# A loop that begins with the first image's offsets, and products with v made on one engine

### What does this kernel compute?

```python
x = x + local_attention(gn(x))     # q, k, v, chans from a 3x3 average; 8 heads
x = x + deformable_conv(gn(x))     # 3x3, 4 groups, modulated

# local attention, per head and pixel, over the 3x3 neighbours n
out = sum_n softmax_n(q . k_n * scale) * v_n
g   = sigmoid(W2 @ relu(W1 @ chans + b1) + b2)
out = Wp @ (out * g + out) + bp

# deformable convolution: 9 taps, 4 groups
dy, dx, mask = conv3x3(x, w_om) + b_om          # 108 channels
v = bilinear(x, y + tap_y + dy, x + tap_x + dx) * sigmoid(mask)
out = relu(sum over taps, channels of w_dcn * v)
```

### What was edited?

In the attention VectorE makes all nine products with `v`, in the order of the neighbours, and then the product of the gate; before, it made seven of them and ScalarE and GpSimd the other two. GpSimd adds all four pairs; before, each of the two made two of these sums. The denominator is summed earlier, before the weights of neighbours 4 and 5 are spread. In the second block the first image's offsets are convolved, split and sent as a piece of their own (256 columns), and the loop starts with these; the convolution of the last two images moves into the loop's fourth image, the windows of groups 3 and 4 and the staging of three of the four sets of rows into its first. VectorE instead of GpSimd finishes the first piece of the row weights, which is one quarter smaller, and the selections of rows and of the first masks are issued as two halves of 64 output partitions. Cut to its core:

```diff
@@ -49,7 +49,7 @@
...
-LEAD = 3
+LEAD = 2
...
@@ -61,19 +61,25 @@
...
-YW = [2 * HW, 2 * HW, HW]
+YW, YP = [HW, 2 * HW, 2 * HW], [0, 1, 3]
...
-MASKS = [{0: (0, 0), 2: (0, 1), 4: (0, 2), 6: (0, 3), 8: (0, 4)}, {0: (0, 5), 2: (1, 0), 6: (1, 1), 8: (1, 2)},
-         {0: (1, 3), 2: (1, 4), 6: (1, 5), 8: (2, 0)}, {0: (2, 1), 2: (2, 2), 6: (2, 3), 8: (2, 4)},
-         {0: (2, 5), 2: (3, 0), 6: (3, 1), 8: (3, 2)}, {0: (3, 3), 2: (3, 4), 6: (3, 5)}, {}, {}]
-
-EARLY = 5
-PAIRS_AT = {(0, 1): (5, 4), (0, 2): (6, 4), (0, 3): (7, 4), (0, 4): (8, 4),
-            (1, 2): (9, 6), (1, 3): (10, 6), (1, 4): (11, 4), (1, 5): (12, 4),
-            (2, 2): (13, 6), (2, 3): (14, 6), (2, 4): (15, 4), (2, 5): (16, 4)}
-PARTS_AT = {(0, m + 1): (2, m) for m in range(5)} | {(1, m + 2): (3, m) for m in range(5)}
-FAR = 3
+MASKS = [{4: (0, 0), 5: (0, 1), 6: (0, 2), 8: (0, 3)}, {0: (0, 4), 2: (0, 5), 6: (1, 0), 8: (1, 1)},
+         {0: (1, 2), 2: (1, 3), 6: (1, 4), 8: (1, 5)}, {0: (2, 0), 2: (2, 1), 6: (2, 2), 8: (2, 3)},
+         {0: (2, 4), 2: (2, 5)}, {0: (3, 0), 2: (3, 1), 6: (3, 2), 8: (3, 3)}, {0: (3, 4), 2: (3, 5)}, {}]
+
+
+PIECES = [(0, 0, HW), (0, HW, BANK), (1, 0, BANK), (2, 0, BANK), (3, 0, BANK)]
+PIECE_OF = {0: 0, 1: 1, 2: 2, 4: 3, 6: 4}
+CONV_BANK = [4, 0, 6, 6, 4]
+EARLY = 3
+PAIRS_AT = {(0, m): (EARLY + m, 4) for m in range(6)} | {
+    (1, 2): (9, 6), (1, 3): (10, 6), (1, 4): (11, 4), (1, 5): (12, 4),
+    (2, 2): (13, 6), (2, 3): (14, 6), (2, 4): (15, 4), (2, 5): (16, 4)}
+PARTS_AT = {(0, m + 1): (2, m) for m in range(5)} | {(1, m + 2): (3, m) for m in range(5)} | {(4, m): (4, m) for m in range(5)}
+STAGE_AT = {(0, 0): 1, (0, 2): 2, (0, 7): 3}
+LAST_CONV = 3
+FAR = 5
...
@@ -346,13 +359,17 @@
                 sp.dma_start(x2seq[:, :].rearrange("c (j h n) -> c j h n", j=J, h=HALVES)[:, :, h, :],
                              images(x2)[h * C:(h + 1) * C]).then_inc(s_x2seq, 16)
 
-            for n in CONV:
-                sp.wait_ge(s_parts, n + 1)
-                for k in "yxm" if n else "ym":
-                    row = "myx".index(k)
-                    for i in range(3):
-                        sp.dma_start(stack[k][i * ND:(i + 1) * ND, n * BANK:(n + 1) * BANK],
-                                     parts[row * ND:(row + 1) * ND, n % 2, i]).then_inc(s_stack[k][n], 16)
+            for p, piece in enumerate(PIECES):
+                for i in range(3):
+                    sp.wait_ge(s_parts, 3 * p + i + 1)
+                    sp.dma_start(*sent("y", piece, i)).then_inc(s_stack["y"][p], 16)
+                for i in range(3):
+                    if p:
+                        sp.dma_start(*sent("x", piece, i)).then_inc(s_stack["x"][p], 16)
+                for i in range(3):
+                    if p:
+                        whole = (piece[0], 0, BANK)
+                        sp.dma_start(*sent("m", whole, i)).then_inc(s_stack["m"][p], 16)
...
@@ -399,16 +416,10 @@
                 nc.gpsimd.tensor_copy(halves[1][C:P, cols], dlog[C:P, cols]).then_inc(s_hib, 1)
 
             pool.wait_ge(s_hib, CHUNKS)
-            pool.wait_ge(s_ev, V_OUT)
-            for t in range(2):
-                pool.wait_ge(s_pbcopy, t + 1)
-                nc.gpsimd.tensor_tensor(grid(prod[:, t * N:(t + 1) * N]), grid(prod[:, t * N:(t + 1) * N]),
-                                        shifted(vpad, t), ALU.mult).then_inc(s_pvpool, 1)
-            pool.wait_ge(s_pvpool, 2)
-            nc.gpsimd.tensor_tensor(prod[:, 0:N], prod[:, 0:N], prod[:, N:2 * N], ALU.add).then_inc(s_pvpool, 1)
-            pool.wait_ge(s_pv, PV[7])
-            nc.gpsimd.tensor_tensor(prod[:, 6 * N:7 * N], prod[:, 6 * N:7 * N], prod[:, 7 * N:8 * N],
-                                    ALU.add).then_inc(s_pvpool, 1)
+            for t in range(0, TAPS - 1, 2):
+                pool.wait_ge(s_pv, PV[t + 1])
+                nc.gpsimd.tensor_tensor(prod[:, t * N:(t + 1) * N], prod[:, t * N:(t + 1) * N],
+                                        prod[:, (t + 1) * N:(t + 2) * N], ALU.add).then_inc(s_pvsum, 1)
...
@@ -419,6 +430,10 @@
             pool.wait_ge(s_eps, 2)
             nc.gpsimd.tensor_tensor(rstd[:, :], vareps[:, :], minushalf[:, :], ALU.pow).then_inc(s_rstd, 1)
 
+            for i in range(3):
+                pool.wait_ge(s_parts, i + 1)
+                pool.dma_start(*sent("x", PIECES[0], i)).then_inc(s_stack["x"][0], 16)
+
...
@@ -429,18 +444,20 @@
 
                 k, w = 3 * i + e, YW[e]
                 d = disty[C:P, k % 2 * BANK:k % 2 * BANK + w]
-                hi = haty[i % 2][C:P, e * BANK:e * BANK + w]
+                hi = haty[i % 2][C:P, YP[e] * HW:YP[e] * HW + w]
                 reach(pool, s_hiy, k + 1, it)
                 settled(pool, it)
                 nc.gpsimd.tensor_scalar(d, d, 1.0, 0.0, ALU.min, ALU.max).then_inc(s_uy, 1)
-                reach(pool, s_uy, 2 * k + 1, it)
+                reach(pool, s_uy, 2 * k - 1, it)
                 settled(pool, it)
                 nc.gpsimd.tensor_scalar(d, d, -1.0, 1.0, ALU.add, ALU.mult).then_inc(s_uy, 1)
-                reach(pool, s_uy, 2 * k + 2, it)
+                reach(pool, s_uy, 2 * k, it)
+                if k == 1:
+                    reach(pool, s_loy, 1, it)
                 nc.gpsimd.tensor_tensor(hi, d, hi, ALU.add).then_inc(s_loy, 1)
 
             def sampling(it):
-                for e in range(3):
+                for e in range(1, 3):
...
@@ -520,19 +537,11 @@
                 nc.scalar.activation(hidden[:, c * BANK:(c + 1) * BANK], bank(3 - c), ACT.Relu,
                                      bias=bias[:, 4:5]).then_inc(s_hid, 1)
 
-            def spread_out(n):
-
-                pos = BORDER.index(n)
-                act.wait_ge(s_pb, pos + 1)
-                nc.scalar.copy(prod[:, n * N:(n + 1) * N], bank(PB[pos % 3], 2)).then_inc(s_pbcopy, 1)
-
-            spread_out(0)
             act.wait_ge(s_chans, 2)
             for c in range(2):
                 act.wait_ge(s_down, c + 1)
                 nc.scalar.activation(gate[:, c * BANK:(c + 1) * BANK], bank(3 - c), ACT.Tanh, bias=b2half[:, :],
                                      scale=0.5).then_inc(s_tanh, 1)
-            spread_out(1)
...
-            act.wait_ge(s_tall, J)
-            act.wait_ge(s_zero, 7)
-            source = images(tall)[C:P, :, -FIRST_ROW * W:(-FIRST_ROW + H) * W].rearrange("p j (r c) -> p j r c", r=H)
-            nc.scalar.copy(shifted(dup[1], 4)[0:C], source).then_inc(s_dup1, 1)
-            nc.scalar.copy(shifted(dup[1], 3)[C:P], source).then_inc(s_dup1, 1)
-
...
+            def second_half():
+
+                act.wait_ge(s_tall, J)
+                act.wait_ge(s_zero, 7)
+                source = images(tall)[C:P, :, -FIRST_ROW * W:(-FIRST_ROW + H) * W].rearrange("p j (r c) -> p j r c", r=H)
+                nc.scalar.copy(shifted(dup[1], 4)[0:C], source).then_inc(s_dup1, 1)
+                nc.scalar.copy(shifted(dup[1], 3)[C:P], source).then_inc(s_dup1, 1)
+
+            def offsets(p):
+
+                n, lo, hi = PIECES[p]
+                act.wait_ge(s_conv, p + 1)
+                o = om[n // 2][:, n % 2 * BANK + lo:n % 2 * BANK + hi]
+                nc.scalar.activation(o, bank(CONV_BANK[p])[0:OM, lo:hi], ACT.Identity, bias=bias[0:OM, 7:8]).then_inc(s_omraw, 1)
+                act.wait_ge(s_omraw, p + 1)
                 nc.scalar.activation(o[0:ND], o[0:ND], ACT.Tanh, scale=0.5).then_inc(s_om, 1)
...
@@ -610,18 +619,19 @@
                             window_out(g, it, src)
                     if (i, m) == (0, 6) and isinstance(it, int):
                         offsets(3)
+                    if (i, m) == (LAST_CONV, 5) and isinstance(it, int):
+                        offsets(4)
 
             offsets(0)
-            window_out(0, 0, 0)
-            act.wait_ge(s_parts, 1)
-            for i in range(3):
-                act.dma_start(stack["x"][i * ND:(i + 1) * ND, 0:BANK], parts[2 * ND:3 * ND, 0, i]).then_inc(s_stack["x"][0], 16)
-            window_out(2, 0, 2)
+            second_half()
             offsets(1)
-            window_out(4, 0, 0)
-            for e in range(3):
-                distance_y(0, e, 0)
-                hat_x(e, 0)
+            distance_y(0, 0, 0)
+            hat_x(0, 0)
+            window_out(0, 0, 2)
+            distance_y(0, 1, 0)
+            hat_x(1, 0)
+            window_out(2, 0, 4)
+            distance_y(0, 2, 0)
             offsets(2)
...
@@ -732,37 +742,29 @@
                 nc.vector.tensor_tensor(grid(prod[:, t * N:(t + 1) * N]), grid(bank(PB[pos % 3], 2)),
                                         shifted(vpad, t), ALU.mult).then_inc(s_pv, 1)
 
-            def pv_sum(a, b):
-
-                dve.wait_ge(s_pv, PV[b])
-                nc.vector.tensor_tensor(prod[:, a * N:(a + 1) * N], prod[:, a * N:(a + 1) * N],
-                                        prod[:, b * N:(b + 1) * N], ALU.add).then_inc(s_pvsum, 1)
-
             low_parts(0)
             low_parts(1)
             dve.wait_ge(s_ev, V_OUT)
```

(255 more changed lines are left out.)

34 lines of the change are left out of this document (16 added, 18 removed).

### What did one profiled run look like?

The page is one execution under the profiler, slowest core; times in us unless marked ns, Lnnn a source line. Parts: engine busy times, 40 slices in busy tenths (PEclk is TensorE's granted clock), DMA queues, the critical chain, the costliest instruction groups (busy, mean ns, idle before and its releaser), DMA issues.

```text
span 213.9 us, 4430 instructions
## 1 busy us (share of the span) xinstructions
PE 189.2 (88%) x1746; PEld 121.7 (57%) x1746; DVE 162.0 (76%) x250; ACT 107.8 (50%) x199; POOL 86.2 (40%) x104
## 2 busy tenths in 40 slices
PE   0599988599989998899996999999989999999980
PEld 0335935444334542355864676767857678688870
DVE  0499779994669765677889977869869699899932
ACT  0227068410003348877875576667766786763000
POOL 9606962926010007754244226116444265451000
PEclk9999999959999999999999999999999999999998
DMA  6930000000040020101100100000000000000000
GB/s 204 300 23 0 3 0 2 3 0 0 0 98 0 3 64 28 35 5 30 32 3 0 53 26 3 12 0 3 17 0 15 0 3 12 5 12 6 14 3 20
DMA packets 8259, 5.54 MB, mean 26 GB/s; under 512 B 4791, under 2 KB 7221, under 8 KB 8233
## 3 DMA queue, kind: packets, MB, share of 16 engines
q1 hardware_dynamic: 7801, 4.19, 7.7%
q10 hardware_dynamic: 432, 1.00, 1.3%
HBM read 2.82 MB, written 0.52 MB: 16 GB/s over the span
## 4 chain that ended last, share of the span: by engine, by line
PE 74%; DVE 12%; ACT 4%; issue 4%; DMA 2%; POOL 2%; SPq 0%; DVEq 0%; ACTq 0%
PE ps L1198 21%; PE ps L1172 11%; PE ps L1098 8%; PE ps L1027 5%; PE ps L995 4%; PE ps L963 3%; PE ps L1115 3%; PE ps L1157 3%; PE ps L1240 3%; PE ps L1246 3%; PE ps L1145 3%; DMA x_parts<-in_x 2%; DVE smp_prod L732 2%; PE ps L978 2%; DVE smp_prod L845 2%
## 5 line engine op out<-in xcount | busy, mean ns | idle before, releaser
L845 DVE TENSOR_TENSOR smp_prod<-ps,hx_selx 128x768 f32<-128x768 f32 x72 | 67.3, 953 | 14.7 <-PE ps L1172 12.6
L1198 PE MATMUL ps<-smp_prod,windows_attention 128*64 128x192 f32 (+2 forms) x512 | 54.5, 336 | 0.0
L435 POOL TENSOR_SCALAR disty<-disty 64x512 f32<-64x512 f32 (+1 forms) x24 | 15.2, 635 | 74.1 <-ACT haty L586 73.9
L1198 PEld LDWEIGHTS ps<-smp_prod,windows_attention 128*64 128x64 f32 x512 | 38.1, 136 | 5.5 <-issue 0.2
L1172 PE MATMUL ps<-haty,by_rows 128*64 128x256 f16 x432 | 38.5, 277 | 2.0 <-DVE smp_prod L845 1.9
L1172 PEld LDWEIGHTS ps<-haty,by_rows 128*64 128x64 f16 x432 | 22.9, 109 | 13.2 <-issue 5.8
L594 ACT ACTIVATE hx_selx<-ps 128x512 f32<-128x512 f32 x36 | 21.2, 589 | 9.6 <-PE ps L1157 9.2
L440 POOL TENSOR_TENSOR haty<-disty,haty 64x512 f16<-64x512 f32 (+1 forms) x24 | 24.5, 1020 | 2.0
L1098 PE MATMUL ps<-conv_staged 128*108 128x512 f32 x48 | 23.9, 610 | 0.0
L596 ACT ACTIVATE hx_selx<-hx_selx 128x512 f32<-128x512 f32 x36 | 22.7, 631 | 1.1
L581 ACT ACTIVATE disty<-ps 128x512 f32<-128x512 f32 (+1 forms) x24 | 12.5, 521 | 11.0 <-PE ps L1145 10.1
(11 more groups left out here) (133 smaller groups left out, 278.7 us busy)
## 6 DMA issues: line engine op xcount, KB each, us to landing
x_parts<-in_x SPq DMA_DIRECT2D x2, 256.0 KB, 4.7
bcast<-in_bcast SPq DMA_DIRECT2D x2, 256.0 KB, 6.5
x2seq<-x_parts SPq DMA_DIRECT2D x2, 256.0 KB, 3.8
out<-x_parts SPq DMA_DIRECT2D x8, 64.0 KB, 2.2
vals_attw<-in_cf ACTq DMA_DIRECT2D x1, 480.0 KB, 5.9
stack_y<-x_parts SPq DMA_DIRECT2D x12, 36.0 KB
stack_m<-x_parts SPq DMA_DIRECT2D x12, 36.0 KB
kept<-in_cf ACTq DMA_DIRECT2D x1, 390.5 KB, 4.3
```

The source lines that it names most:

```text
L435: nc.gpsimd.tensor_scalar(d, d, 1.0, 0.0, ALU.min, ALU.max).then_inc(s_uy, 1)
L845: nc.vector.tensor_tensor(pairs, rows, cols.unsqueeze(1).to_broadcast([P, QUARTERS, HW]), ALU.mult).then_inc(s_mult, 1)
L1198: return nc.tensor.matmul(dst[:, at:at + strips * 3 * SP].rearrange("p (s k n) -> p s k n", k=3, n=SP), rows, sampled(i, ki, m, first, str ...
```

### How long did it take before?

| | us |
|---|---|
| median of 3 runs | 215.15 |
| lowest, highest | 214.79, 216.56 |
| the profiled execution, its own time | 215.96 |
| the profiled execution, span in the trace | 213.9 |

### Faster or slower?

The edit saved 3.2% of the run time.

| | before | after |
|---|---|---|
| median, us (4 runs each) | 215.72 | 208.4 |
| lowest, highest, us | 214.79, 216.56 | 208.3, 210.01 |
| ratio, 95% interval | | 0.9679 [0.9613, 0.9746] |
| profiled execution, us | 215.96 | 208.33 |
| span in the trace, us | 213.9 | 206.5 |

What follows compares the result with a forecast made beforehand. TensorE was taken to bound both changed stretches, the attention's end and the loop. From 215.15 us, 4 us for the attention and 2 us for the loop were subtracted, giving 209.0 us, with a range of 204.5 to 214.

Steps and rivals of the forecast that it cites:

- 4 us from the attention: End of the attention: 3 to 5 us off, 4 likeliest, if idle time before the totals no longer costs the clock.
- 2 us from the loop: Second block's loop: TensorE's idle time ahead of it, 1 to 2 us, plus about 1 us from selecting rows in halves.
- the early start: Ahead of the loop: its first product comes about 10 us earlier, but only TensorE's idle time, 1 to 2 us, is won.
- the halves: In the loop: selecting rows in halves gains about 1 us.
- The mechanism was as forecast: Attention: first total some 3 us earlier, before the denominator's reciprocal; last waits only for a sum ending 2.5 us after product 7.
- GpSimd was to keep up with VectorE: Attention: GpSimd makes four sums of about 2.4 us, one for each pair of VectorE's products (2.36 us), so it keeps up.
- the idle time ahead of them: Attention's end: TensorE idles 1.30 us, then sums at half clock; eight slow pieces took 6.5 us instead of 3.6.
- 10 were forecast: Loop's start: first product, at 86.16 us, comes about 10 us earlier from a convolution half as wide.
- paid back, as forecast: Loop: convolution of two images and two window groups move behind its first product; TensorE, busy 27.94 of 30 us, pays there.
- The rival on the slow side, 217 us: First image: engines wait for each other, low-clock first total delays weight spreading; gains lost, about 217 us; slower by over 1%: 0.09.

### Why was the prediction right, and where its terms were not?

The forecast was 209.0 us, in a range of 204.5 to 214, and 208.4 us was measured. That the total came out so close is luck: it was added up as 4 us from the attention and 2 us from the loop (1 to 2 us from the early start and about 1 from the halves), and these gave 2.1 and about 5.

**Half of the gain is the issue in halves, and it was sized at 1 us.** Added alone to the kernel before it took 215.45 to 211.78 us; taken back alone from the kernel after it took 208.4 to 211.97 us: 3.6 to 3.7 us of the 7.3. This was the step that failed most: "about 1 us from selecting rows in halves", for which the forecast gave no working. Of the loop's products most write 64 output partitions, in pairs side by side. A product that writes 128 lies between them, and at one such place the time from the start of the products ahead to the start of those behind was 1.47 us with two products of full width and 1.17 us in halves. The reverse edit on the kernel after, which made the 144 products that select columns into 72 of full width, in 36 groups of two, cost 3.8 us although it took away 72 weight loads. At one of its groups the load path stood idle for 0.20 us where the width changed to 128 and for 0.21 us where it changed back, and not between the two products of 128; ahead of all these loads together it was idle for 7.1 us, instead of 0.0. So what costs is the change of width between neighbours, not the count or the size of the loads. The Trainium skill, "TensorEngine Tiling (Array Packing)", section "Key Properties", states that changing the tiling mode drains the TensorE. The traces agree: the idle times of 0.20 and 0.21 us stand at the changes alone. The net price was about 0.1 us of kernel time for each of the 36 groups of full-width products that the change split (3.6/36).

**The attention was sized at 4 us and gave 2.1.** The mechanism was as forecast: with the totals, the products that sum in PSUM, started 3.3 us earlier and GpSimd adding the pairs, the last total ends earlier. One step was not quite so: GpSimd was to keep up with VectorE, and the third total waits 1.29 us for a sum of GpSimd. The size came from a profile in which TensorE ran at 1.2 GHz for about 7 us, with eight pieces in 6.5 us instead of 3.6, and the forecast put that down to the idle time ahead of them. The same kernel profiled again had the same idle times of 1.34 and 1.30 us and full clock, and 1.3 us less span. At equal clock the stretch from the first spreading of weights to the projection is 22.6 us before and 20.2 us after, 2.4 us, and the attention part alone took the kernel from 215.45 to 213.37 us. Filling the idle time with two unused products left the time at 215.5 us: that trace had full clock in the attention and the low clock in the loop instead. Why the clock falls in some executions and at one place or another was not settled.

**The early start was sized at 1 to 2 us and gave 1.4.** The loop's first product came 14.2 us earlier. Of these, 3.85 us were won before the second block; from its first convolution to the loop it is 11.2 us instead of 21.6, so the new start is worth 10.4 us there, and 10 were forecast. The forecast put them down to the narrower convolution alone; a part is that the piece of row weights which the first product needs is half as wide and is finished by VectorE in 0.7 us, where GpSimd took 4.0. Most of the 10 us was paid back, as forecast: with no halves on either side, the first image took 21.2 us instead of 17.4 and the fourth, with the last convolution, 19.6 instead of 14.5. The kernel with attention and early start but no halves took 211.97 us, against 213.37 with the attention alone. The traces of these two show 0.7 us of this: 0.8 us won ahead of the first convolution, 0.6 us won from there to the end, and 0.7 us lost at the very start, where the last part of the input took 6.05 us from issue to landing instead of 5.35. This loss stands in every trace with the new start (5.87 to 6.05 us) and in none without it (5.21 to 5.35); its cause was not tried, and where the other 0.7 us of the 1.4 lie is open.

**The rival on the slow side, 217 us, did not come.** It had the two engines wait for each other in the first image, and the first total, at low clock, hold up the spreading of weights. TensorE's idle time from the first convolution to the end was 11.8 us before and 11.5 us after, so the waits did not grow, and the first total ran at full clock, four pieces in 1.98 us.

### What carries over to other kernels?

Where one engine is busy over nine tenths of the time, ask first what makes its own stream shorter, and only then what starts it earlier: a loop that started 10 us earlier was worth 1.4 us, a change of form in 52 small products 3.6 us. Look for the few products whose width in output partitions differs from that of their neighbours, and give them the neighbours' width, even at twice the count. Before a low clock in a trace is priced, profile the same kernel twice: if it moves or goes, it belongs to that execution and not to the code.

### What did the runs show of the hardware that was not expected?

- Two products of 64 output partitions, each with its own load (109 ns), were cheaper than one of 128 (97 ns) among neighbours of 64: 3.6 us for 36 groups.
- Between a product of 64 output partitions and one of 128 TensorE's load path stood idle for about 0.2 us, at one place 0.20 us towards 128 and 0.21 us back; between two of 128 it did not.
- The idle time ahead of it does not by itself decide the low clock: 1.34 and 1.30 us of idle at the same two places came with a clock of 0.50 in one execution of the kernel and of 1.00 in another.
- A sum of 128x1024 f32 took VectorE 2.68 us while GpSimd worked at the same time, and took GpSimd 2.36 us; a product of the same size with one operand in PSUM took VectorE 1.2 us. Whether the first is slow because of GpSimd was not tried.
